# All tiles through gathered experts, and the MLP of four tiles in one pass

### Which function is being tuned?

```python
x = x + tanh(g_xattn[0]) * xattn(layernorm(x), ctx, ctx, ...)   # Wt, Wp, Wg, Wz, gamma, beta
x = x + tanh(g_ffn[0]) * ffn(layernorm(x), ...)

def ffn(hidden_states, Wq, keys, down_embed, up_embed, Wg, Wu, Wd):
    q = hidden_states @ Wq.T
    ...
    sx, ix = jax.lax.top_k(sim[0], TOPK)              # 4 heads, 128 keys, the best 8
    sy, iy = jax.lax.top_k(sim[1], TOPK)
    all_scores = (sx[..., :, None] + sy[..., None, :]).reshape(b, t, HEADS, TOPK * TOPK)
    all_indices = (ix[..., :, None] * NUM_KEYS + iy[..., None, :]).reshape(b, t, HEADS, TOPK * TOPK)
    scores, pk = jax.lax.top_k(all_scores, TOPK)
    indices = jnp.take_along_axis(all_indices, pk, axis=-1)
    down = down_embed[indices]                        # 4096 experts: a larger index is cut to the last
    up = up_embed[indices]
    w = jnp.einsum('btd,bthkd->bthk', hidden_states, down)
    w = jax.nn.silu(w) * jax.nn.softmax(scores, axis=-1)
    experts_states = jnp.einsum('bthk,bthkd->btd', w, up)
    mlp = jax.nn.silu(hidden_states @ Wg.T) * (hidden_states @ Wu.T) @ Wd.T
    return mlp + experts_states
```

### Which lines change?

All 32 tiles are gathered, 1024 indirect DMAs instead of 864. The bounds check, the 33rd slot and the clearing of the ring are gone: VectorE cuts the index to the last row, and every slot is fetched. The ring has 8 groups instead of 6. The MLP of four tiles is computed at once, an eighth of its inner width at a time, with 512 tokens as moving operand; it goes to a bank of its own and is added to `x1` apart from the experts, and `x1` itself is stored.

```diff
-DENSE_TILES = 5
-PERIOD = 5
-BLOCKS = 8
...
+BATCH = 4
...
-    RING = 6
+    RING = 8
...
+    up_at, down_at = {}, {}
+    for b in range(BATCHES):
+        begin = GROUPS * (BATCH * b + 2) + 2
+        for q in range(PARTS):
+            up_at[begin + (4 * q if b + 1 < BATCHES else 3 * q // 2)] = b, q
+        for t in range(BATCH):
+            down_at[GROUPS * (BATCH * b + 6) + 1 + 2 * t if b + 1 < BATCHES else GROUPS * B - 2 + t] = BATCH * b + t
...
-            for g in range(RING):
-                pool.memset(rows[:, GS * g:GS * (g + 1), :], 0.0).then_inc(rows_cleared, 1)
...
                     for j in range(GS):
                         pool.indirect_dma_start(
-                            rows[:, GS * (n % RING) + j, :], None, table,
-                            bass.IndirectOffsetOnAxis(ap=idx[:, c.i % 2, GS * g + j:GS * g + j + 1], axis=0),
-                            bounds_check=LAST - 1, oob_is_err=False).then_inc(gathered[n % RING], 16)
+                            rows[:, GS * (n % RING) + j, :], None, table,
+                            bass.IndirectOffsetOnAxis(ap=idx[:, c % 2, GS * g + j:GS * g + j + 1], axis=0)).then_inc(gathered[n % RING], 16)
...
+                ffn_chain.did(dve.scalar_tensor_tensor(out=flat_ix[:, :], in0=key_no[:, 0:SLOTS], scalar=float(NKEYS),
+                                                       in1=key_no[:, SLOTS:2 * SLOTS], op0=ALU.mult, op1=ALU.add))
+                ffn_chain.settle()
+                dve.tensor_scalar(idx[:, i % 2, :], flat_ix[:, :], float(LAST), None, ALU.min).then_inc(idx_ready, 1)
...
+            def add_experts(i):
+                dve.wait_ge(rows_used, GROUPS * (i + 1))
+                dve.scalar_tensor_tensor(out=x1_of(i), in0=ps_g[:, 0:D], scalar=gains[:, 1:2], in1=x1_of(i),
+                                         op0=ALU.mult, op1=ALU.add).then_inc(experts_added, 1)
+
+            def gate(b, q):
+                dve.wait_ge(u_ready, PARTS * b + q + 1)
+                dve.wait_ge(a_taken, a_fill["gate", (b, q)] + 1)
+                dve.tensor_tensor(mlp_part(b, q), mlp_part(b, q), ps_u[:, :], ALU.mult).then_inc(u_taken, 1)
+
+            def add_mlp(i):
+                dve.wait_ge(m_ready, i + 1)
+                dve.wait_ge(experts_added, i + 1)
+                dve.scalar_tensor_tensor(out=x1_of(i), in0=ps_m[:, 0:D], scalar=gains[:, 1:2], in1=x1_of(i),
+                                         op0=ALU.mult, op1=ALU.add).then_inc(finished, 1)
...
+            def mlp_up(b, q):
+                need(pe, a_taken, a_fill["gate", (b, q)])
+                for kt in range(KT):
+                    made = pe.matmul(ps_a[:, :], wg_sb[:, kt, P * q:P * (q + 1)], ht[:, b % 2, kt, :],
+                                     start=(kt == 0), stop=(kt == KT - 1))
+                made.then_inc(a_ready, 1)
+                need(pe, u_taken, PARTS * b + q)
+                for kt in range(KT):
+                    made = pe.matmul(ps_u[:, :], wu_sb[:, kt, P * q:P * (q + 1)], ht[:, b % 2, kt, :],
+                                     start=(kt == 0), stop=(kt == KT - 1))
+                made.then_inc(u_ready, 1)
+
+            def mlp_down(i):
+                b, t = divmod(i, BATCH)
+                pe.wait_ge(u_taken, PARTS * (b + 1))
+                need(pe, finished, i)
+                for q in range(PARTS):
+                    made = pe.matmul(ps_m[:, 0:D], mlp_part(b, q)[:, P * t:P * (t + 1)], wd_sb[:, q, :],
+                                     start=(q == 0), stop=(q == PARTS - 1))
+                made.then_inc(m_ready, 1)
```

More of the change, by code:

```diff
@@ L20 @@
 MINUS_GUESS = float(0x5F3759DF - (1 << 22) - (1 << 31))
-Tile = namedtuple("Tile", "dense i at begin")
-DENSE_TILES = 5
-PERIOD = 5
-BLOCKS = 8
[L34 to L47, removed]
+BATCH = 4
+NORM_X, PRODUCTS, SUMS, MEANS, VAR, AFFINE, RESIDUAL = range(1, 8)
+NORM_H, TURN, SIMS, TOPS, PAIRS, DECODE, SHARES = 0, 0, 1, 2, 3, 4, 5
+ADD_EXPERTS = 2
 def need(eng, sem, value):
@@ L98, in gated_block @@
     LAST = EXPERTS - 1
-    XS = EXPERTS // NKEYS
-    XC = XS // BLOCKS
-    RING = 6
+    RING = 8
     DIAGS = 3
[L103 to L173, removed]
@@ L177, in gated_block @@
[L177 to L192, removed]
@@ L193, in gated_block @@
-    assert len(ends) == len(maxima) == B and len(gates) == 2 * B
+    X1S = 12
+    BATCHES = B // BATCH
+    assert GROUPS == PARTS == 8 and B % BATCH == 0
+    up_at, down_at = {}, {}
[5 more added lines that the diff above has]
+            down_at[GROUPS * (BATCH * b + 6) + 1 + 2 * t if b + 1 < BATCHES else GROUPS * B - 2 + t] = BATCH * b + t
@@ L195, in gated_block @@
+    assert len(up_at) == BATCHES * PARTS and len(down_at) == B
+    a_fill = {}
+    for seg in range(GROUPS * B):
+        if seg == 0:
+            a_fill["turn", 0] = len(a_fill)
+        if seg % GROUPS == TURN and seg // GROUPS + 1 < B:
+            a_fill["turn", seg // GROUPS + 1] = len(a_fill)
+        if seg in up_at:
+            a_fill["gate", up_at[seg]] = len(a_fill)
+    assert len(a_fill) == B + BATCHES * PARTS
     with ExitStack() as stack:
@@ L364, in bank_of, with x1_of, ht_of, mlp_part @@
-        def bank_of(k):
-            return ps_sim[k % 2], s_ready[k % 2], s_taken[k % 2], s_fill[k % 2]
-        def mlp_key(n, hf):
-            return ("mlp", n.dense, n.i, hf)
+        m_ready = sem("m_ready")
+        finished = sem("finished")
+        block = stack.enter_context(nc.Block())
+        def x1_of(i):
+            return x1[:, i % X1S, :]
+        def ht_of(i):
+            return ht[:, i // BATCH % 2, :, P * (i % BATCH):P * (i % BATCH + 1)]
+        def mlp_part(b, q):
+            return mlp_m[:, PARTS * (b % 2) + q, :]
@@ L411, in _ @@
             sp.dma_start(wd_sb[:, :, :], wd_t).then_inc(mlp_loaded, 16)
-            load(by_at[2])
-            load(by_at[3])
-            load_down(0)
-            load_down(1)
-            for win in range(windows + 1):
-                for seg in range(GROUPS):
-                    for n, step in attending(win, seg):
-                        if step == SUMS and n.at + 2 < B:
-                            load(by_at[n.at + 2])
-                    for k in steps(TURN_TABLE_AT, (win, seg)):
-                        if k + 2 < BLOCKS:
-                            load_down(k + 2)
-                        else:
-                            load_up(DT[0], k + 2 - BLOCKS)
-                    for d, here in under_way(win, seg):
-                        for k in steps(RAISE_AT, here):
-                            if k + 2 < BLOCKS:
-                                load_up(d, k + 2)
-                            elif d.i + 1 < DENSE_TILES:
-                                load_up(DT[d.i + 1], k + 2 - BLOCKS)
-                        if here == FINISH_AT:
-                            store(d)
-                    if seg == 2 and win > 0:
-                        store(G[win - 1])
+            load(2)
+            load(3)
+            for seg in range(GROUPS * (B + 1)):
+                if seg % GROUPS == SUMS and seg // GROUPS + 4 < B:
+                    load(seg // GROUPS + 4)
+                if seg - 1 in down_at:
+                    store(down_at[seg - 1])
             for k in range(2):
@@ L440, in _ @@
         def _(pool):
-            pool.iota(key_count, [[1, NKEYS]], base=0, channel_multiplier=0).then_inc(count_ready, 1)
-            for g in range(RING):
-                pool.memset(rows[:, GS * g:GS * (g + 1), :], 0.0).then_inc(rows_cleared, 1)
-            pool.memset(first_wide[:, :, :], 0.0).then_inc(wide_cleared, 1)
-            pool.wait_ge(rows_cleared, RING)
-            for c in G:
-                pool.wait_ge(idx_ready, c.i + 1)
+            for c in range(B):
+                pool.wait_ge(idx_ready, c + 1)
                 for g in range(GROUPS):
-                    n = GROUPS * c.i + g
+                    n = GROUPS * c + g
                     need(pool, rows_used, n - RING + 1)
@@ L489, in _ @@
             sum_g, mean_g = sc[:, 16:17], sc[:, 17:18]
[L490 removed]
+            dm, q_var, half_att2, half_var_x, rs_x = (sc[:, k:k + 1] for k in range(18, 23))
             scale_x, shift_x = sc[:, 23:24], sc[:, 24:25]
[L493 to L498 removed]
@@ L562, in sim, with norm_h, key_tops @@
+            def norm_h(i):
+                dve.wait_ge(x1_ready, i + 1)
+                mean, rstd = normed(ffn_chain, x1_of(i), 1)
+                dve.tensor_scalar(h[:, i % 2, :], x1_of(i), mean, rstd, ALU.subtract, ALU.mult).then_inc(h_ready, 1)
             def sim(ph):
                 return ps_sim[ph // HEADS][:, NKEYS * (ph % HEADS):NKEYS * (ph % HEADS + 1)]
-            def key_tops(n):
-                for f in range(2):
-                    dve.wait_ge(s_ready[f], s_fill[f]["sims", n.dense, n.i] + 1)
+            def key_tops(i):
+                dve.wait_ge(s_ready, i + 1)
@@ L569, in key_tops @@
                 hold(dve, dve_held)
                 for ph in range(NH2):
```

(237 more changed lines are left out.)

525 lines of the change are left out of this document (115 added, 410 removed).

### What does the profiler show before the change?

How to read it: one execution, slowest core, us unless ns; L and a number is a source line. 1 busy time by engine, 2 the same in 40 slices (tenths; PEclk the granted TensorE clock), 3 DMA queues, 4 the chain that set the end, 5 groups by cost and what they waited for, 6 DMA issues and landing times. The chain is left out here.

```text
span 1321.3 us, 22839 instructions
## 1 busy us (share of the span) xinstructions
PE 1144.5 (87%) x6360; PEld 969.7 (73%) x6360; DVE 1009.1 (76%) x5131; ACT 563.5 (43%) x1505; POOL 920.5 (70%) x876
## 2 busy tenths in 40 slices
PE   5587788899888889988788998879889997988998
PEld 3376676788767778877677887768778776877887
DVE  5876887778778877878877886887787688777653
ACT  1243354444334363433545443344643434454343
POOL 3777576677766776776677677666767766676774
PEclk7698999999999999999999999999999999999999
DMA  4333222133312122332122232321223222111332
GB/s 163 111 91 93 64 78 58 52 96 92 114 55 59 50 60 71 115 94 74 53 57 53 73 108 79 87 67 50 61 69 109 80 85 66 43 44 55 80 97 67
DMA packets 109727, 101.52 MB, mean 77 GB/s; under 512 B 47596, under 2 KB 84588, under 8 KB 109152
## 3 DMA queue, kind: packets, MB, share of 16 engines
q0 software_dynamic: 69120, 57.72, 16.8%
q1 hardware_dynamic: 40048, 42.21, 10.1%
q10 hardware_dynamic: 432, 0.14, 0.0%
HBM read 264.64 MB, written 4.19 MB: 203 GB/s over the span
## 5 line engine op out<-in xcount | busy, mean ns | idle before, releaser
L454 POOL DMA_INDIRECT rows<-in_table,idx x864 | 907.7, 1051 | 388.3 <-issue 259.8
L1068 PE MATMUL ps_g<-rows,diag 128*128 128x256 f32 x1728 | 425.6, 390 | 55.5 <-ACT diag L885 55.5
L885 ACT ACTIVATE diag<-consts_sb,w 128x128 f32<-128x128 f32 x864 | 275.4, 389 | 413.2 <-DVE w L712 413.1
L1068 PEld LDWEIGHTS ps_g<-rows,diag 128*128 128x128 f32 x1728 | 326.4, 195 | 124.2 <-ACT diag L885 70.6
L702 DVE CUSTOM_DVE_ANT_0 products<-h,rows 128x256 f32<-128x256 f32 x864 | 346.3, 417 | 23.4 <-DMA rows<-in_table,idx 17.7
L1032 PE MATMUL ps_sim<-wk_sb,ht_g 128*128 128x512 f32 x216 | 104.7, 630 | 23.7 <-ACT ht_g L866 12.1
L1044 PE MATMUL ps_u<-ht_g,wu_sb 128*128 128x128 f32 x864 | 110.6, 283 | 15.2 <-DVE mlp_m L720 15.2
L1044 PEld LDWEIGHTS ps_u<-ht_g,wu_sb 128*128 128x128 f32 x864 | 105.3, 199 | 16.1 <-DVE mlp_m L720 16.1
L1044 PE MATMUL ps_a<-ht_g,wg_sb 128*128 128x128 f32 x864 | 106.4, 276 | 0.0
L1044 PEld LDWEIGHTS ps_a<-ht_g,wg_sb 128*128 128x128 f32 x864 | 103.9, 192 | 2.0
L1054 PE MATMUL ps_g<-wd_sb,mlp_m 128*128 128x256 f32 x432 | 102.9, 381 | 0.0
(11 more groups left out here) (139 smaller groups left out, 1387.4 us busy)
## 6 DMA issues: line engine op xcount, KB each, us to landing
up_sb<-in_table SPq DMA_DIRECT2D x48, 512.0 KB
rows<-in_table,idx POOLq DMA_INDIRECT x864, 2.8
x_sb<-in_x SPq DMA_DIRECT2D x32, 128.0 KB, 2.3
ctx_sb<-in_ctx SPq DMA_DIRECT2D x32, 128.0 KB, 2.7
out_y<-o_sb SPq DMA_DIRECT2D x32, 128.0 KB, 2.4
wg_sb<-in_wg_t SPq DMA_DIRECT2D x1, 1024.0 KB, 8.4
wu_sb<-in_wu_t SPq DMA_DIRECT2D x1, 1024.0 KB, 10.1
wd_sb<-in_wd_t SPq DMA_DIRECT2D x1, 1024.0 KB, 12.0
```

Of the source, the lines that this page charges most:

```text
L454: pool.indirect_dma_start(rows[:, GS * (n % RING) + j, :], None, table, bass.IndirectOffsetOnAxis(ap=idx[:, c.i % 2, GS * g + j:GS * g + j ...
L885: made = act.activation(diag[:, n % DIAGS, j - 1, :] if j else diag_last[:, :], ident, ACT.Copy, scale=w[:, c.i % 2, GS * g + j:GS * g + j ...
L1068: made = pe.matmul(ps_g[:, 0:D], diag[:, n % DIAGS, j - 1, :] if j else diag_last[:, :], up, start=(s == 0), stop=(s == SLOTS))
```

### How fast was the old version?

| | before |
|---|---|
| time, median of 3 runs | 1325.55 us (1325.49 to 1326.41) |
| profiled execution, its time | 1323.06 us |
| its span, first to last instruction | 1321.3 us |
| TensorE matmul busy | 1144.5 us (87%) |
| VectorE busy | 1009.1 us (76%) |
| ScalarE busy | 563.5 us (43%) |
| GpSimd busy | 920.5 us (70%) |
| DMA, moved in all | 101.52 MB, 77 GB/s |
| mean granted TensorE clock | 0.968 |

### What was predicted before the run?

GpSimd, which issues the row gathers, was taken as the bound: 34.8 us before the first gather + 1383 us of gathers + 12.8 us of tail + 3 us between span and time = 1434 us; predicted 1436 us, range 1385 to 1495.

### Faster or slower?

Slower: a run takes 11.1% more time than it did.

The changed kernel takes 1471.02 us (median of 8 runs, 1469.99 to 1474.85) against 1325.36 us before in the same job: a ratio of 1.1107, 95% interval 1.1095 to 1.1119. It is slower by 146 us. The profiled execution took 1473.77 us, its span 1471.9 us; the mean granted TensorE clock was 0.896, before 0.968.

What follows compares the result with a forecast made beforehand.

Steps and rivals of the forecast that it cites:

- The gathers alone set the time, 1024 x 1.351 us.: On GpSimd: 1024 issues at 1.351 us each (1051 ns and 0.30 us gap) take 1383 us; the ring should stop waiting.
- The low case: On GpSimd: if every issue took the shortest 1.00 us, the time would be 1387 us.
- the 259.8 us of gaps: On GpSimd before the change: gaps of 0.30 us after nearly every issue, waiting for nothing, 774 of them.
- Landings come later but should still keep pace, unless the many reads of the same last row are slow.: On the DMA engines: 268 MB with no slot skipped makes rows land later, yet fast enough; no time added.
- The exception: On the DMA engines: many reads of the same last row might be slow; no size given.
- The 72% of the DMA engines: Expected DMA busy share with no slot skipped: 268 MB at the rate where 57.72 MB took 16.8%.
- The strongest way to the other side: On GpSimd: an issue without bounds check might take 0.90 us, pitch 1.20 us, time 1280 us; faster had chance 0.08.
- TensorE does not exceed that: On TensorE: 1144.5 us plus 125 us for five tiles' experts is 1270 us, below the gathers' 1383 us.
- 12.8 us of tail.: At the kernel's end, after the last gather: 12.8 us added to the forecast time.

### Why was the prediction right, and where its sum was not?

The forecast was slower, 1436 us in a range of 1385 to 1495 us; the kernel took 1471.0 us. The 146 us of loss have two parts, and the larger is the main cause. About 90 us come from fetching one and the same table row over and over: some three quarters of the slots are cut to the last row, their reads go to one address, and the DMA engines are full (share 0.97 from 40 to 1240 us). With 128 copies of that row at the end of the table, same bytes and same packets, the share was 0.73 and the time 1381.0 us. GpSimd's waits beyond the start show where the loss sat: 78.4 us for VectorE's late indices and 28.9 us for the ring, with the copies 7.6 us each.

The other 56 us are in the main GpSimd's: with the copies, 1024 gathers in place of 864, at an issue and a gap of 1.29 us, take 1321.5 us from the first to the last (before, 1273.7 us), with hardly a wait between them. That is as long as the whole kernel before, and a start of 36.8 us and an end of 22.5 us come on top (before, 34.8 and 12.8 us). That the issues do set this time shows in a run with the fetches spread over the table (1380.0 us): with 124 of the issues left out, it took 1268.7 us, 111 us less of the 160 us that they would take at 1.29 us. Their bytes fell away too, but the rows landed after 3.7 us in both runs, at a DMA share of 0.73 and 0.70, so the transfers were the limit in neither. What the wider MLP and the larger ring each gave was not tried apart.

- **"The gathers alone set the time, 1024 x 1.351 us."** Right that the five dense tiles, once gathered, add issues that nothing hides; wrong in the size. The 1.351 us were those of an issue with a bounds check. Without the check an issue took 980 ns on average and 940 ns at least, where it had 1051 ns and, in nearly all rows of the timeline, 1.00 us or more. With the check put back in the changed kernel it was 1023 ns, and 994 ns at least. The issues themselves were thus worth 1024 x 1.28 = 1311 us, not 1383 us. The low case, every issue at 1.00 us, comes to 1382 us with the gap of 0.30 us, not to 1387 us. And 21.4 us of the 259.8 us of gaps lie ahead of the first gather, so that GpSimd was in its own pace for some 1146 of the 1274 us and not 1168 us.
- **"Landings come later but should still keep pace, unless the many reads of the same last row are slow."** The exception was the case, and this is the step that failed: the slow reads of one row were named, but the sum had no term for them. The 72% of the DMA engines that were scaled up from the bytes are close to what was measured once the copies were there (66.9% for the gathers alone). With one address the same 268.5 MB took 90.4%, a landing went from 2.8 us before to 9.4 us, and each step from gather to gather took 1.374 us in place of the 1.28 us of issue and gap. That this lies so near the forecast 1.351 us is chance: one term was too large by the check, and another was missing.
- **The strongest way to the other side, an issue of 0.90 us without its check, for 1280 us.** The mechanism was real but gave 0.07 us an issue, not the 0.15 us that it needed; at 1.28 us the issues alone are 1311 us of the 1325 us there were.
- **"TensorE does not exceed that", at 1270 us or less.** Right: it was busy 1116.6 us, and idle more than before. Its clock was granted at 0.89 in the middle of the run (0.97 before), but the run with copies had 0.91 and was 90 us faster.
- **"12.8 us of tail."** It was 28.8 us: the last four tiles' second MLP products (3.45 us each, 13.8 us together) all come after the last gather, in the chain that ends the kernel. The run with copies had 22.5 us, with three of the four in its chain. By these chains the 10 to 16 us are a cost of doing the MLP four tiles at a time that the sum left out; no run placed these products otherwise.

Putting the bounds check back, so that indices of the last row are skipped (and, without a 33rd slot, their part of the sum left out), is no cure by itself: the changed kernel then took 1426.5 us, 45 us less. It empties the DMA engines (share 0.22), but pays for the check in each issue (1023 ns against 987 ns with the copies, 37 us over 1024), and its first gather came at 43.8 us, 7 us later than with the copies. In the kernel before, with its dense tiles, fetching every slot cost 25 us.

The Trainium skill, in "Perfetto Trace Analysis", section "DMA Instruction — SWDGE (GPSIMD)", says that the profiled end of such an instruction is when its descriptors have been generated, not when the data has moved. The traces agree: an instruction took 980 ns with the one hot row and 987 ns with the copies, while the data landed after 9.4 and 3.7 us, so the instruction's row could not show the loss.

The Trainium skill, in "DMA: Bandwidth & Descriptors", section "Specifications", gives some 358 GB/s as the memory's limit for one core; as an estimate, 268.5 MB would then take 750 us and not be a limit. No run here reached that rate, and the measurement decides: 200 GB/s at a share of 0.97 with the one hot row, 213 GB/s at 0.73 with the copies.

### What carries over to other kernels?

Before replacing a skip by a clamp, count how many reads the clamp sends to one address: the transfer may be as large as planned and still take far longer (a landing of 9.4 us against 3.7 us here). Copies of that row, one for each partition, gave the 90 us back here and cost nothing but 256 KB of table. Price an indirect gather by the issue in the form that it will have (here 0.30 us of gap and 0.98 us without, 1.02 to 1.05 us with a bounds check), and ask of work that moves from TensorE to gathers whether the issuing engine has that time left. When an issue's row looks healthy, read the time to landing and the DMA share beside it.

### What did the runs show of the hardware that was not expected?

- Reads of one 2 KB row by most of the descriptors made the gathers dearer by 44%: 162 ns of one DMA engine per row (90.4% of 1471.9 us x 16 engines / 131072 rows) against 113 ns with 128 copies of it. It is no fixed price: with the same hot row in the kernel before, at 1.50 us from gather to gather in place of 1.374 us, it was 142 ns.
- With one hot address, halving the bytes of each read left 142 ns a row at 1 KB, a share of 0.89 and 1412.9 us. How much of the 20 ns less is due to the bytes is not shown. Whether 1 KB reads of different rows would be much cheaper was not tried.
- 128 different addresses, 256 KB, were enough: 1381.0 us, as with reads spread over the whole table (1380.0 us). Fewer copies were not tried, nor what in the memory or the DMA engines makes one address slow.
- The bounds check costs GpSimd some 50 ns an issue (shortest 994 ns against 940 ns), and not only where an index is skipped: in the kernel before with every index let through, the shortest was 992 ns, and 993 ns with the skip.
